# An LSTM with causal attention on one core: keys, values, weights and rows read where they lie, not from staging tiles

## The chip, the core and the metric

One core of a Trainium2 chip. The metric is the device time of one execution of the whole program in microseconds (us). Of the engines, PE is TensorE (its weight loads are listed as PEld), DVE is VectorE, ACT is ScalarE, POOL is GpSimd, and SP is the queue that issues all DMAs here.

## What is computed

Two residual layers on x of shape 2 x 1024 x 256 (batch, positions, features). The first is an LSTM over the 1024 positions, one after the other; the second is causal attention with 16 heads of 16 features, with one extra key and value made from a condition vector, and an output projection.

```
x_proj = x @ Wx + b
def step(carry, xp_t):
    h_bar = xp_t + prev_h @ Wh
    i, f, o = sigmoid(h_bar[:, 0:3H]);  g = tanh(h_bar[:, 3H:4H])
    next_c = f * prev_c + i * g
    next_h = o * tanh(next_c)
x = x + lstm(x)
q, k, v = split(x @ c_attn_w + c_attn_b);  k, v = concat([k_img, k]), concat([v_img, v])
attn = softmax(causal(q @ k.T / sqrt(16)) + mask)
x = x + (attn @ v) @ c_proj_w + c_proj_b
```

## The kernel before, in words

**Stages.** The 1024 positions are cut into 8 blocks of 128 (`ph` in the code, called stage 0 to 7 here). While the LSTM runs through the block of stage s, the attention of block s-1 is computed in its shadow. A stage is 8 bodies (`n`). A body is 16 LSTM steps (`st`) and the attention of one tile: one batch row and 4 of the 16 heads, 8 tiles in all. Stage 0 has no attention; there, PE, DVE and POOL compute the gate inputs `x @ Wx + b` of later positions, in chunks of 64 positions and pieces of 256 columns. After stage 7 a tail of 8 bodies (`last_body`) computes the attention of the last block with no LSTM beside it.

**One LSTM step** is a ring through three engines. PE adds `h @ Wh` into the two gate banks (L485, 40 small matmuls, called `group`), DVE transposes the gates (L1059, L1056, L1062), ACT takes tanh (L885), DVE computes the cell with a custom multiply-add (L1046: four in a step, both operands in `state`), ACT takes tanh again (L893), DVE makes the new h (L1068: two in a step, both operands in `tanh_oc`), and PE starts the next step. L1059 runs once in a step, so the distance of two of its starts is the length of a step. Attention work stands between the steps in each engine's own order, which the code writes out by `st`; nothing is reordered by a scheduler. PE, for one, projects the queries at `st` 2 and the keys at `st` 3 (L643, L644), takes scores for the row maxima at 4 to 8 (L514), multiplies the values at 7 to 9 (L542) and takes the transposed scores at 10 to 15 (L526).

**Staging.** `kv_all` holds keys and values of all 8 tiles in SBUF. PE reads none of it directly: SP copies the tile's keys by DMA to `kst` (L313), its values to `vst` (L337), the tile's weights to `wst` (L327), the rows to `x1st` (L304) and, in stage 0, the positions to `x_st` (L276). New keys are written by ACT to `kst` and then copied by DMA to `kv_all` (L323). POOL copies three small tiles in every body: `bst` (L439, 2 x 256 elements, as soon as the keys are projected), `vimg_st` (L444) and `kimg_st` (L447). From stage 2 on POOL also rounds the old keys of the tile to the type in which PE takes them for the maxima: L435, `kst` to `k_rounded`, 128 x 128 elements for every earlier block, in every body, when the DMA to `kst` has landed; in the tail L462 does it. PE waits on a semaphore for each of these (`wst_in`, `bst_ready`, `kimg_ready`, `k_rounded`, `x1st_in`, `vimg_ready`, `vst_in`).

**Stage 0 on POOL.** `split` (L407 to L414) makes three bf16 parts of each piece of gate inputs, four POOL instructions for a piece; SP stores a chunk to DRAM (L268) and loads it back later, 8 positions at a time (L272).

## Time and profile before

| | us |
|---|---|
| three timed runs | 2596.06, 2598.97, 2601.93 |
| their median | 2598.97 |
| the profiled execution | 2603.3 |
| its span, first to last instruction | 2601.5 |
| PE busy | 2367.6 (91%) |
| DVE busy | 1941.0 (75%) |
| ACT busy | 1109.4 (43%) |
| POOL busy | 289.2 (11%) |
| DMA queues, share of 16 engines | 11.7% + 1.2% + 0.2% |

How to read it: times in the trace are from the start of the span. Stage 0 goes from 39 to 364 us, stages 1 to 7 begin at 364, 655, 935, 1219, 1510, 1802 and 2101 us, and the tail runs from 2409 us to the end. "Idle before" in a row is the time for which the engine did nothing ahead of it, with what ended the wait. The busy share of an engine says little by itself: in the LSTM's ring each engine waits for another in turn, so an engine with a share of 11% lengthens the program if it holds up a link of the ring.

### The profile page before, as it was taken

To read this page: it belongs to the slowest core of one execution; us is meant where nothing else is said; L and a number is where in the kernel's file an instruction comes from. 1 tells how busy PE (TensorE), PEld (TensorE's weight loads), DVE (VectorE), ACT (ScalarE), POOL (GpSimd) and SP (SyncE) were. 2 spreads that over 40 slices of the span, in tenths; PEclk is the share of its full clock that TensorE was granted. 3 is DMA by queue.
4 is the path that set the end of the run, shared out by engine and by line. 5 is a ranking of instruction groups with operands and counts; after the bars stand their busy time and mean duration, and the time that the engine had idled before them with its cause. 6 is when DMAs were issued, how large, how long until landed. Compare 5 with 4: busy or idle time off the path is not lost.

```text
span 2601.5 us, 138937 instructions
## 1 busy us (share of the span) xinstructions
PE 2367.6 (91%) x57464; PEld 1700.0 (65%) x57464; DVE 1941.0 (75%) x15710; ACT 1109.4 (43%) x4931; POOL 289.2 (11%) x527
## 2 busy tenths in 40 slices
PE   4878889999999999999999999999999999999898
PEld 2444466666666666666676666766776777777666
DVE  4777767777777777777777778887788778777443
ACT  1333334444444444444444444444544454454232
POOL 3455430000000000000000000000000000000110
PEclk8999989999999999999999999999999999998899
DMA  4211110000100010110111111111111111111111
GB/s 154 62 51 50 53 53 21 26 24 24 34 30 26 29 33 28 34 34 31 37 36 33 38 40 37 34 42 38 44 39 44 39 47 40 45 46 35 61 70 59
DMA packets 79209, 110.99 MB, mean 43 GB/s; under 512 B 8718, under 2 KB 45966, under 8 KB 78195
## 3 DMA queue, kind: packets, MB, share of 16 engines
q1 hardware_dynamic: 78580, 102.11, 11.7%
q8 instruction: 455, 7.45, 1.2%
q14 instruction: 174, 1.43, 0.2%
HBM read 21.07 MB, written 15.47 MB: 14 GB/s over the span
## 4 chain that ended last, share of the span: by engine, by line
PE 67%; DVE 27%; issue 4%; ACT 2%; DMA 1%; POOL 0%; SPq 0%; DVEq 0%; POOLq 0%
PE gates_ps L485 35%; PE scores_ps L526 12%; DVE products L1046 6%; DVE gates_t L1059 4%; DVE state L1056 4%; DVE gates_t L1062 4%; PE scores_ps L514 2%; DVE q_head L1137 2%; PE misc_ps L643 2%; DVE mx L1035 2%; DVE h_ring L1068 2%; ACT tanh_oc L893 2%; PE misc_ps L644 1%; PE misc_ps L661 1%; PE misc_ps L704 1%
## 5 line engine op out<-in xcount | busy, mean ns | idle before, releaser
L485 PE MATMUL gates_ps<-Wh,h_ring 128*2 128x128 f32 (+1 forms) x40960 | 1112.9, 252 | 35.9 <-DVE h_ring L1068 31.4
L885 ACT ACTIVATE state<-gates_t 128x6 f32<-128x6 f32 x2048 | 436.0, 213 | 1132.4 <-DVE gates_t L1059 1018.9
L485 PEld LDWEIGHTS gates_ps<-Wh,h_ring 128*2 128x2 f32 x40960 | 772.7, 84 | 164.4 <-DVE h_ring L1068 68.0
L1046 DVE CUSTOM_DVE_ANT_1 products<-state 128x4 f32<-128x4 f32 x4096 | 548.2, 171 | 3.2
L1059 DVE STREAM_TRANSPOSE gates_t<-gates_ps 128x96 f32<-128x96 f32 x1024 | 288.4, 282 | 342.5 <-PE gates_ps L485 326.0
L893 ACT ACTIVATE tanh_oc<-state 128x4 f32<-128x4 f32 x2048 | 421.2, 206 | 174.6 <-DVE state L1046 57.5
L1068 DVE SCALAR_TENSOR_TENSOR h_ring<-tanh_oc 128x2 f32<-128x2 f32 x2048 | 364.4, 178 | 164.6 <-ACT tanh_oc L893 146.1
L485 PE MATMUL gates_ps<-xp_st,pick_rows 128*2 128x128 bf16 x8200 | 294.7, 218 | 139.5 <-DVE state L1056 108.4
L1056 DVE STREAM_TRANSPOSE state<-gates_ps 128x32 f32<-128x32 f32 x2048 | 392.9, 192 | 0.0
L526 PE MATMUL scores_ps<-q_head,kst 128*128 128x128 f32 x2304 | 356.0, 291 | 19.6 <-DVE q_head L1137 18.2
L526 PEld LDWEIGHTS scores_ps<-q_head,kst 128*128 128x128 f32 x2304 | 290.0, 192 | 97.3 <-issue 58.6
L1046 DVE DVE_READ_ACCUMULATOR2_ANT state<- 128x1 f32 x4096 | 336.2, 82 | 0.0
L485 PEld LDWEIGHTS gates_ps<-xp_st,pick_rows 128*2 128x2 bf16 x8200 | 124.7, 79 | 316.7 <-issue 253.5
L1062 DVE STREAM_TRANSPOSE gates_t<-gates_ps 128x96 f32<-128x96 f32 x1024 | 283.2, 277 | 3.5 <-PE gates_ps L485 3.5
L1035 DVE TENSOR_REDUCE mx<-scores_ps 128x1 f32<-128x512 f32 (+3 forms) x320 | 161.5, 523 | 0.0
L876 ACT ACTIVATE PT<-scores_ps 128x512 f32<-128x512 f32 (+3 forms) x320 | 146.6, 458 | 5.4 <-PE scores_ps L529 3.8
L447 POOL COPY kimg_st<-KIMG 128x4 f32<-128x4 f32 x56 | 10.4, 185 | 991.8 <-PE misc_ps L536 991.8
L514 PE MATMUL scores_ps<-k_rounded,q_rounded 32*128 32x512 f32 (+3 forms) x320 | 116.6, 430 | 0.3 <-POOL k_rounded L435 0.3
L629 PE MATMUL scores_ps<-Wx,x_st 128*128 128x256 f32 x256 | 90.0, 433 | 0.0
L542 PE MATMUL pv_ps<-PT,vst 128*32 128x128 f32 x2304 | 89.6, 279 | 0.3 <-issue 0.3
L643 PE MATMUL misc_ps<-x,wst 128*128 128x128 f32 x448 | 79.7, 300 | 0.0
L643 PEld LDWEIGHTS misc_ps<-x,wst 128*128 128x128 f32 x448 | 58.4, 190 | 25.0 <-issue 25.0
(143 smaller groups left out, 1892.8 us busy)
## 6 DMA issues: line engine op xcount, KB each, us to landing
wst<-Wqk SPq DMA_DIRECT2D x65, 256.0 KB, 2.4
gate_inputs<-xp_parts SPq DMA_DIRECT2D x51, 256.0 KB
xp_st<-gate_inputs SPq DMA_DIRECT2D x130, 96.0 KB, 2.0
x1st<-x SPq DMA_DIRECT2D x64, 128.0 KB, 2.2
kst<-kv_all SPq DMA_DIRECT2D x24, 256.0 KB, 2.3
vst<-kv_all SPq DMA_DIRECT2D x8, 512.0 KB, 2.9
kv_all<-kst SPq DMA_DIRECT2D x56, 64.0 KB, 1.8
vst<-kv_all SPq DMA_DIRECT2D x8, 448.0 KB, 3.1
```

The source lines that it names most:

```text
L485: last = mm(gp[b][LANES * j:LANES * j + BATCH, lo:hi], lhsT, rhs[:, at + lo:at + hi], start=start, stop=stop, skip_group_check=True, tile_ ...
L514: last = mm(bank[:, 0:nb * BLOCK], q_r[quad(j), :], k_r[quad(j), c * BLOCK:(c + nb) * BLOCK], start=True, stop=c + nb < total, skip_group_ ...
L526: last = mm(o, kst[:, kb * BLOCK:(kb + 1) * BLOCK], q_head[:, j, :], start=True, stop=kb != total - 1, skip_group_check=True)
L643: mm(misc[:, 0:BLOCK], wst[:, which, k, :], X1[cur][:, k, n // TILES, :], start=k == 0, stop=False)
L885: nc.scalar.activation(gates[:, b, :, 0:O_AT].rearrange("p r g -> p g r"), Tsb[b][:, :].rearrange("p (g r) -> p g r", g=O_AT)[:, :, 0:BATC ...
L893: nc.scalar.activation(TOC[b][:, :, :], oc[:, :, b, 0:BATCH], ACT.Tanh).then_inc(tc_done[b], 1)
L1035: return v.reduce_max(mx[:, j, at:at + 1], S[j][:, 0:min(CHUNK, B - c) * BLOCK], AX)
L1046: last = v.tensor_tensor_reduce(out=products[b][:, r, :].rearrange("p (a k) -> p a k", a=2), in0=state[:, now, at:at + 8].rearrange("p (a ...
L1056: v.transpose(state[:, nxt, at:at + LANES], gp[b][:, IFG:HALF]).then_inc(t_done[b], 1)
L1059: v.transpose(Tsb[0][:, :], gp[0][:, 0:IFG]).then_inc(ifg_done[0], 1)
L1062: v.transpose(Tsb[1][:, :], gp[1][:, 0:IFG]).then_inc(ifg_done[1], 1)
L1068: v.scalar_tensor_tensor(ring[:, st, b, :], TOC[b][:, 0, :], 1.0, TOC[b][:, 1, :], ALU.add, ALU.mult).then_inc(h_done[b], 1)
```

## The change

Every staging tile of the list above is gone, with its DMAs, its POOL copies and PE's waits for them. PE takes weights from `Wqk` and `Bqk`, rows from `X1` and `xT`, keys and values from `kv_all`, and the condition's key and value from `KIMG` and `VIMG`. ACT writes new keys straight to `kv_all`. `k_rounded` grows from one tile's keys to those of all 8 tiles (32 KB in each partition), so each block of keys is rounded once, by ACT, when it is made, and POOL's L435 and L462 are gone. To make room, `Wx`, `bx` and the weights of the condition lie in parts of `kv_all` that are free until stage 1. PE waits for the second batch of loads once in stage 0, and ACT waits for POOL's last split ahead of the first `exp`, since both use the tile `PT`. No matmul, no DVE instruction and no ACT instruction is added or removed.

```
-        x_st = sb("x_st", [P, 2, KT, XCH * BATCH])
-        wst = sb("wst", [P, 2, KT, P])
-        bst = sb("bst", [2, 2, P])
-        x1st = sb("x1st", [P, KT, BLOCK])
-        kst = sb("kst", [P, SEQ])
-        vst = sb("vst", [P, PHASES, P])
-        kimg_st = sb("kimg_st", [P, QUADS])
-        vimg_st = sb("vimg_st", [QUADS, P])
+        Wx = kv_all[:, 4, :].rearrange("p (k c) -> p k c", k=KT)
+        bx = kv_all[:, 5, 0:GATES * D]
-        k_r = sb("k_rounded", [P, SEQ], F32R)
+        k_r = sb("k_rounded", [P, BODIES, SEQ], F32R)
...
-                        sp.dma_start(kst[:, 0:(B - 1) * BLOCK], kv_all[:, n, 0:(B - 1) * BLOCK]).then_inc(kst_in, 16)
-                    stage_x(0, next_chunk[0])
-                        sp.dma_start(kv_all[:, n, (B - 1) * BLOCK:B * BLOCK],
-                                     kst[:, (B - 1) * BLOCK:B * BLOCK]).then_inc(k_stored, 16)
-                    sp.dma_start(wst[:], Wqk[:, next_tile]).then_inc(wst_in, 16)
-                    sp.dma_start(vst[:, 0:B, :].rearrange("p k m -> p (k m)"),
-                                 kv_all[:, n, SEQ:SEQ + B * P]).then_inc(vst_in, 16)
...
-                if ph > 1:
-                    pool.wait_ge(kst_in, 16 * (tiles_before(ph, n) - BODIES + 1))
-                    old_keys = (ph - 1) * BLOCK
-                    nc.gpsimd.tensor_tensor(k_r[:, 0:old_keys], kst[:, 0:old_keys],
-                                            zero[:, :].to_broadcast([P, old_keys]), ALU.add).then_inc(k_rounded, 1)
-                pool.wait_ge(misc_ready, misc_use(ph, n, new, old, "k") + 1)
-                nc.gpsimd.tensor_copy(bst[:], Bqk[:, (n + 1) % TILES]).then_inc(bst_ready, 1)
...
-                        if not which:
-                            pe.wait_ge(wst_in, 16 * (T + 1))
-                            pe.wait_ge(bst_ready, T + 1)
                             pe.wait_ge(x1_evac, 2 * BODIES * ph)
                         for k in range(KT):
-                            mm(misc[:, 0:BLOCK], wst[:, which, k, :], X1[cur][:, k, n // TILES, :], start=k == 0, stop=False)
+                            mm(misc[:, 0:BLOCK], Wqk[:, n % TILES, which, k, :], X1[cur][:, k, n // TILES, :], start=k == 0, stop=False)
...
-                        wait(act, k_stored, 16 * T if B < PHASES else 16 * BODIES * (PHASES - 1))
-                        nc.scalar.activation(k_r[:, (B - 1) * BLOCK:B * BLOCK], misc[:, 0:BLOCK], ACT.Copy)
-                        nc.scalar.activation(kst[:, (B - 1) * BLOCK:B * BLOCK], misc[:, 0:BLOCK],
+                        nc.scalar.activation(k_r[:, n, (B - 1) * BLOCK:B * BLOCK], misc[:, 0:BLOCK], ACT.Copy)
+                        nc.scalar.activation(kv_all[:, n, (B - 1) * BLOCK:B * BLOCK], misc[:, 0:BLOCK],
                                              ACT.Copy).then_inc(misc_free, 1)
...
+                    if ph == 1 and not inner(n) and st == 10:
+                        act.wait_ge(xp_split, 4 * PIECES * (2 * BODIES + 1))
```

Where instructions stand, word for word (names of tiles as in the code, `misc_ready` counts what PE has put into the bank `misc_ps`). POOL, the last tile of stage 1 and the first of stage 2, before:

```order
L439 COPY bst<-Bqk 2x256 [waits misc_ready]
L444 COPY vimg_st<-VIMG 4x128 [waits vimg_used]
L447 COPY kimg_st<-KIMG 128x4 [waits misc_ready]
L435 TENSOR_TENSOR k_rounded<-kst,zero 128x128 [waits kst_in]
L439 COPY bst<-Bqk 2x256 [waits misc_ready]
L444 COPY vimg_st<-VIMG 4x128 [waits vimg_used]
```

POOL in the changed kernel, its last instructions, which end stage 0:

```order
L321 TENSOR_TENSOR xp_parts<-PT,zero 128x256 [waits xp_out,xp_add]
L324 TENSOR_TENSOR PT<-PT,xp_parts 128x256 [waits xp_split]
L326 TENSOR_TENSOR xp_parts<-PT,zero 128x256 [waits xp_split]
L328 TENSOR_TENSOR xp_parts<-PT,xp_parts 128x256 [waits xp_split]
L63 UNCONDITIONAL_BRANCH
```

After stage 0 POOL has nothing left. PE at `st` 4 of the same tile of stage 2, between two LSTM steps, before:

```order
L485 MATMUL gates_ps<-Wh,h_ring 2x128 x4
L649 MATMUL misc_ps<-kimg_st,qT 128x4 [waits kimg_ready,misc_free]
L514 MATMUL scores_ps<-k_rounded,q_rounded 128x256 [waits exp_done_0,k_rounded]
L517 MATMUL scores_ps<-tri_h,identh 128x128
L514 MATMUL scores_ps<-k_rounded,q_rounded 128x256 [waits exp_done_0]
```

and in the changed kernel:

```order
L344 MATMUL gates_ps<-Wh,h_ring 2x128 x4
L509 MATMUL misc_ps<-KIMG,qT 128x4 [waits misc_free]
L373 MATMUL scores_ps<-k_rounded,q_rounded 128x256 [waits exp_done_0]
L376 MATMUL scores_ps<-tri_h,identh 128x128
L373 MATMUL scores_ps<-k_rounded,q_rounded 128x256 [waits exp_done_0]
```

PE's matmuls keep their order and shapes; the waits for POOL are gone.

## Rows read from the trace of the kernel before

**Rows 1.** The page: busy time, and granted clock in 40 slices.

```profile
PE 2367.6 (91%) x57464; PEld 1700.0 (65%) x57464; DVE 1941.0 (75%) x15710; ACT 1109.4 (43%) x4931; POOL 289.2 (11%) x527
...
PEclk8999989999999999999999999999999999998899
```

**Rows 2.** Timeline, stage 3 (start us, us, engine line op, count, idle before).

```profile
1117.42 0.28 DVE L1059 STREAM_TRANSPOSE gates_t<-gates_ps 128x96 f32<-128x96 f32 x1 [0.52 <-PE gates_ps L485]
...
1117.61 0.71 PE L643 MATMUL misc_ps<-x,wst 128*128 128x128 f32 x4
...
1119.57 0.28 DVE L1059 STREAM_TRANSPOSE gates_t<-gates_ps 128x96 f32<-128x96 f32 x1 [0.57 <-PE gates_ps L485]
...
1119.76 0.71 PE L643 MATMUL misc_ps<-x,wst 128*128 128x128 f32 x4
...
1120.95 0.39 POOL L439 COPY bst<-Bqk 2x256 f32<-2x256 f32 x1 [4.60 <-PE misc_ps L644]
...
1120.99 0.36 DVE L1068 SCALAR_TENSOR_TENSOR h_ring<-tanh_oc 128x2 f32<-128x2 f32 x1 [0.17 <-ACT tanh_oc L893]
...
1121.88 0.28 DVE L1059 STREAM_TRANSPOSE gates_t<-gates_ps 128x96 f32<-128x96 f32 x1 [0.52 <-PE gates_ps L485]
```

**Rows 3.** Timeline, stage 5: a step with a key rounding in it.

```profile
1587.73 0.28 DVE L1059 STREAM_TRANSPOSE gates_t<-gates_ps 128x96 f32<-128x96 f32 x1 [0.52 <-PE gates_ps L485]
...
1588.76 1.04 POOL L435 TENSOR_TENSOR k_rounded<-kst,zero 128x512 fp32r<-128x512 f32 x1 [6.41 <-DMA kst<-kv_all]
1588.82 1.06 DVE L1068 SCALAR_TENSOR_TENSOR h_ring<-tanh_oc 128x2 f32<-128x2 f32 x2
...
1590.66 0.28 DVE L1059 STREAM_TRANSPOSE gates_t<-gates_ps 128x96 f32<-128x96 f32 x1 [0.78 <-PE gates_ps L485]
```

**Rows 4.** Busy time of L1068 in stages 1, 4, 5, 6, 7 (stretch, length, busy, count, clock).

```profile
364.00:655.00 291.00, 42.92 (x256) 0.98 0.09 27
1219.00:1510.00 291.00, 42.70 (x256) 1.00 0.11 35
1510.00:1802.00 292.00, 47.31 (x256) 1.00 0.12 39
1802.00:2100.00 298.00, 48.57 (x256) 1.00 0.12 41
2100.00:2409.00 309.00, 42.31 (x254) 0.97 0.13 43
```

**Rows 5.** The same of L1046: stages 3, 6 and 7.

```profile
935.00:1219.00 284.00, 66.85 (x1024) 1.00 0.10 32
1802.00:2100.00 298.00, 64.02 (x1024) 1.00 0.12 41
2100.00:2409.00 309.00, 66.72 (x1016) 0.97 0.13 43
```

**Rows 6.** One line's instructions: L1068 (count, then min/median/max ns).

```profile
L1068 DVE SCALAR_TENSOR_TENSOR h_ring<-tanh_oc x2048: 147/161/1282, 40.8 to 2411.9; 128x2 f32<-128x2 f32 x187
```

**Rows 7.** Timeline, stage 7: the seventh tile's first and next tile's first step, a stall between.

```profile
2328.51 0.28 DVE L1059 STREAM_TRANSPOSE gates_t<-gates_ps 128x96 f32<-128x96 f32 x1 [0.48 <-PE gates_ps L485]
...
2337.64 0.73 PE L485 MATMUL gates_ps<-Wh,h_ring 128*2 128x128 f32 x24 [0.91 <-DVE h_ring L1068]
...
2373.60 0.28 DVE L1059 STREAM_TRANSPOSE gates_t<-gates_ps 128x96 f32<-128x96 f32 x1 [0.48 <-PE gates_ps L485]
```

**Rows 8.** Busy time in a stretch of that tile (PE, PEld, DVE, ACT, POOL, clock).

```profile
2335.00:2350.00 15.00, 14.00 (x223) 8.71 (x215) 9.62 (x65) 4.08 (x20) 1.80 (x2) 0.65 0.07 25
```

**Rows 9.** One line's instructions: L500 reads xT in place, L629 a staged copy.

```profile
L500 PE MATMUL scores_ps<-Wx,xT x16: 379/634/795, 14.1 to 19.5; 128*128 128x256 f32 x16
...
L629 PE MATMUL scores_ps<-Wx,x_st x256: 379/483/796, 39.9 to 362.7; 128*128 128x256 f32 x128
```

**Rows 10.** Timeline of the tail: key rounding beside the query update.

```profile
2474.37 1.68 POOL L462 TENSOR_TENSOR k_rounded<-kv_all,zero 128x896 fp32r<-128x896 f32 x1 [1.40 <-PE gates_ps L517]
...
2475.64 1.18 DVE L1183 TENSOR_TENSOR q_head<-qT,misc_ps 32x128 f32<-32x128 f32 x4 [0.48 <-PE misc_ps L772]
```

More of the change, by code:

```diff
@@ L384, in _ @@
             sp.wait_ge(out_stored, 16 * BATCH * PHASES)
-            sp.wait_ge(wst_in, 16 * (BODIES * PHASES + 1))
             sp.wait_ge(xp_out, 16 * PARTS * (CHUNKS + 1))
-            for u in range(2):
-                sp.wait_ge(x_in[u], 16 * (BODIES + 1))
         @block.gpsimd
@@ L417, in _ @@
                 split(c, c + 1, 0)
-            pool.wait_ge(loaded, 16 * len(REST))
-            nc.gpsimd.tensor_copy(bst[:], Bqk[:, 0]).then_inc(bst_ready, 1)
-            def body(ph, n, lstm, new, old):
-                if ph == 0:
-                    for i in range(2 * PIECES):
-                        split(i % PIECES, PIECES * (2 * n + 1) + i + 1, 2 * n + 1 + i // PIECES)
-                if not new:
-                    return
-                first = ph == 1 and not inner(n)
-                if first:
-                    pool.wait_ge(img_made, 1)
-                    nc.gpsimd.tensor_copy(kimg_st[:], KIMG[:, 0]).then_inc(kimg_ready, 1)
-                if ph > 1:
-                    pool.wait_ge(kst_in, 16 * (tiles_before(ph, n) - BODIES + 1))
-                    old_keys = (ph - 1) * BLOCK
-                    nc.gpsimd.tensor_tensor(k_r[:, 0:old_keys], kst[:, 0:old_keys],
-                                            zero[:, :].to_broadcast([P, old_keys]), ALU.add).then_inc(k_rounded, 1)
-                pool.wait_ge(misc_ready, misc_use(ph, n, new, old, "k") + 1)
-                nc.gpsimd.tensor_copy(bst[:], Bqk[:, (n + 1) % TILES]).then_inc(bst_ready, 1)
-                wait(pool, vimg_used, tiles_before(ph, n))
-                if first:
-                    pool.wait_ge(img_made, 3)
-                nc.gpsimd.tensor_copy(vimg_st[:], VIMG[:, n]).then_inc(vimg_ready, 1)
-                pool.wait_ge(misc_ready, misc_use(ph, n, new, old, "img2") + 1)
-                nc.gpsimd.tensor_copy(kimg_st[:], KIMG[:, (n + 1) % BODIES]).then_inc(kimg_ready, 1)
@@ L475, in _ @@
-            last_bodies(last_body)
+            for n in range(BODIES):
+                for i in range(2 * PIECES):
+                    split(i % PIECES, PIECES * (2 * n + 1) + i + 1, 2 * n + 1 + i // PIECES)
         @block.tensor
@@ L530, in scores_t, with image_scores_t, values @@
                 last.then_inc(p2_ready[c // CHUNK], 1)
-            def image_scores_t():
+            def image_scores_t(tile):
                 o = misc[0:QUADS, 0:BLOCK]
-                mm(o, kimg_st[:, :], qT[:, :], start=True, stop=False)
+                mm(o, KIMG[:, tile, :], qT[:, :], start=True, stop=False)
                 mm(o, MT[:, MAX_ROW::LANES], ident[:, :], start=False, stop=True).then_inc(misc_ready, 1)
-            def values(blocks, total):
+            def values(tile, blocks, total):
                 for kb in blocks:
                     for j in range(QUADS):
-                        last = mm(PV[quad(j), 0:BLOCK], vst[:, kb, quad(j)], PT[:, j, kb, :],
+                        last = mm(PV[quad(j), 0:BLOCK], kv_all[:, tile, SEQ + kb * P + LANES * j:SEQ + kb * P + LANES * (j + 1)], PT[:, j, kb, :],
                                   start=False, stop=kb == total - 1, skip_group_check=True,
@@ L647, in body @@
                         open_misc("img1")
[L648 to L651 removed]
+                        if first:
+                            pe.wait_ge(img_made, 1)
+                        mm(misc[:, 0:QUADS], qT[:, :], KIMG[:, n, :], start=True, stop=True).then_inc(misc_ready, 1)
                     if new and st in (4, 5, 6):
@@ L684, in body @@
                         if some:
-                            last = values(some, Bold)
+                            last = values(last_tile, some, Bold)
                             if some[-1] == Bold - 1:
@@ L839, in last_body @@
                     for_max(6)
-                pe.wait_ge(vimg_ready, T + 1)
                 pe.wait_ge(misc_free, last_use(n, "img2") + 1)
-                mm(PV[:, 0:BLOCK], vimg_st[:, :], PTi[:, :], start=True, stop=False,
-                   skip_group_check=True).then_inc(vimg_used, 1)
-                pe.wait_ge(vst_in, 16 * (T + 1))
-                values(range(0, CHUNK), PHASES)
+                mm(PV[:, 0:BLOCK], VIMG[:, n, :], PTi[:, :], start=True, stop=False,
+                   skip_group_check=True)
+                values(n, range(0, CHUNK), PHASES)
                 if start:
@@ L848, in last_body @@
                 pe.wait_ge(exp_done[1], QUADS * (late + 1))
-                values(range(CHUNK, PHASES), PHASES).then_inc(pv_ready, 1)
+                values(n, range(CHUNK, PHASES), PHASES).then_inc(pv_ready, 1)
                 if start:
```

169 lines of the change are left out of this document (39 added, 130 removed).

## The prediction

> **What bounds the kernel now.** I read the page first: PE is busy for 91% of the span and DVE for 75% [rows 1], so neither is simply full, and a share says nothing about the ring. The timeline of a few steps says more. The starts of L1059 are the clock of the program. In stage 3 the step that holds the query projection takes 1119.57 - 1117.42 = 2.15 us, and the next one, with the key projection, 1121.88 - 1119.57 = 2.31 us [rows 2], though PE's work in both is the same four matmuls (0.71 us each time) and one bias product. So in steps without special work the ring of PE, DVE and ACT sets the pace at a little over 2.1 us, and what lengthens one of its DVE links lengthens the program.
>
> The reader is to see what stands in the longer step: POOL's copy L439 runs from 1120.95 to 1121.34, and the second L1068, which makes h, starts at 1120.99 and takes 0.36 us [rows 2] where its median is 0.161 us [rows 6]. It ends when POOL's copy ends. The same at larger size in stage 5: the key rounding L435 runs from 1588.76 to 1589.80, the two L1068 take 1.06 us together, and the step takes 1590.66 - 1587.73 = 2.93 us instead of 2.15 [rows 3]. A POOL instruction of 11% busy time holds up DVE, and DVE is on the chain.
>
> **The change part by part.**
>
> POOL's instructions after stage 0. They are 48 roundings L435, 56 copies of each of the three kinds, and L462 and copies in the tail; all go. The price is read from the lengthening of the two DVE lines of the ring that have both operands in SBUF.
> - L1068: busy time less 0.161 us for each instruction [rows 4, 6]. Stage 1: 42.92 - 41.22 = 1.70; stage 4: 42.70 - 41.22 = 1.48; I take 1.6 for each of stages 1 to 4, which is 6.4, or 0.2 us for each of 32 copies L439, as in rows 2. Stage 5: 47.31 - 41.22 = 6.1. Stage 6: 48.57 - 41.22 = 7.35. Stage 7: 42.31 - 254 x 0.161 = 1.4.
> - L1046: stage 6 is the lowest, 64.02 us for 1024 [rows 5], and I take it as undisturbed. Stage 3: 66.85 - 64.02 = 2.8. Stage 7: 66.72 and eight records short, 0.5, gives 67.2 - 64.0 = 3.2. Together 6.0.
> - How much of it reaches the step: 0.20 us on L1068 made the step 0.16 longer [rows 2], a share of 0.8; in stage 5 about 0.88 us (1.04 less the usual 0.16) made 0.78 [rows 3], a share of 0.9. Sum: 6.4 x 0.8 + (6.1 + 7.35 + 1.4 + 6.0) x 0.9 = 5.1 + 18.8 = 23.9 us. The ends: if all lengthening counts, 27.3; if that of L1046 is nothing but scatter between stages, 5.1 + 13.4 = 18.5.
>
> What is late next in those steps: after the cut each is the projection step with nothing against it, and the neighbour in rows 2 shows it at 2.15 us. I let no step fall below that.
>
> The clock's fall in stage 7. The seventh tile takes 2373.60 - 2328.51 = 45.09 us [rows 7]; the other seven take (309 - 45.1)/7 = 37.7 us, with the length of the stage from rows 4. In it PE stands idle for 0.91 us ahead of 2337.64, released by L1068 [rows 7], and then the granted clock is 0.65 in the mean over 2335 to 2350 [rows 8], so for most of that time the lower of its two levels, 1.2 instead of 2.4 GHz. The excess is 7.4 us, about 1.0 of which is the stall itself (counted above), so the fall cost 6.4. That stall is one of POOL's roundings and goes; I count 6.4. Its ends are 0, if another gap brings the fall about, and 6.4. Of the slices in which the page's clock reads 8 [rows 1], each 65 us long, the 37th is this one; the first is the start, the sixth holds the condition's small matmuls (325 to 390 us) and the 38th the tail's start: the change leaves these as they are.
>
> The waits on PE. Seven semaphore waits of a tile go. The first matmul of the query projection waited for four semaphores and started 1117.61 - 1117.42 = 0.19 us after L1059; that of the key projection waited for one and started 1119.76 - 1119.57 = 0.19 us after it [rows 2]. I take 0; the cover is PE's own running group, and without it the rows could not show a price.
>
> Reading in place. All operands keep their width and their step of one element. L500 reads `xT` in place and L629 its staged copy, and the fastest of each takes 379 ns [rows 9]. I take 0 for all matmuls; the other end is a rival below.
>
> The staging DMAs. Behind them in SP's queue stand only the loads of gate inputs, which wait for PE's steps anyway, and the stores of the rows. I take 0; if transfers slowed anything, it is a gain, and a rival.
>
> Stage 0. POOL's splits stay, PE's and DVE's work stays, and the copies of x that go were not waited for. 0. PE's new wait for the loads comes in the second body of stage 0, at 39 + 325/8 = 80 us, and queued behind it on PE is only the next step; ACT's new wait comes ten steps into stage 1, for a split of stage 0, with the first exp behind it: 0 for both.
>
> The tail. L462 runs from 2474.37 to 2476.05, beside DVE's L1183, which takes 1.18 us for four, as L1183 does without it, since one of its operands lies in PSUM [rows 10]; the bodies there are PE's. 0.
>
> Sum: 23.9 + 6.4 = 30.3 us. Against the profiled execution: 2603.3 - 30.3 = 2573. The three timed runs lie 1.4 to 7.2 us under the profiled one, their median 4.3; part of that may be the very fall of the clock, so I take 3 off and predict **2570 us**.
>
> The Trainium skill, page "SBUF — State Buffer", section "Who interferes with whom", has a rule for this: a DVE instruction with two SBUF inputs and a GpSimd instruction that reads SBUF exclude each other for a whole instruction, the first to start wins, and a DVE instruction with a single SBUF input, outside the fast modes with two ports, is not touched. The trace agrees where it can be read: L1068 is held to the end of L439, and L1183 beside L462 is not. The same section says that DMAs contend with no engine; by that rule the transfers that go are worth nothing, where I leave a few us open.
>
> **The rivals.**
> - *Only the roundings count* (the delay in the key step comes from something else there, say ACT's two writes of the keys). For: it comes in each key step, when ACT writes. Against: L1068 ends with the copy. The 5.1 us of stages 1 to 4 would stay, and 24 x 0.16 x 0.9 = 3.5 of stages 5 to 7: 2570 + 9 = 2579.
> - *The transfers count too.* For: PE's own instructions come by DMA too. Against: in rows 2 and 3 every excess is explained by POOL. A tenth of a us for each of 56 bodies would give 5.6 us more: 2564.
> - *The clock falls elsewhere instead.* The fall followed a gap of 0.91 us, and other gaps remain, in stage 0 and in the tail. One fall more costs 6.4: 2576 to 2583 for one or two.
> - *Slower: reading in place costs PE.* Weights for the scores and values come from a tile of 64 KB a partition instead of a small one. Scores and values each take 8 tiles x 36 key blocks x 4 heads x 2 passes = 2304 matmuls; 30.3 us over 4608 is 6.6 ns, from which on the gain is eaten; at 10 ns more for each the kernel takes 2570 + 46 = 2616. Against: rows 9, and that L500 and L629 agree to the ns.
> - *Nothing moves* (DVE's waiting was slack that ACT or PE fills): 2599. Against: rows 2 and 3, where the step itself is longer.
>
> **How the numbers follow.** Chances: my forecast 0.64, only the roundings 0.08, the transfers too 0.12, falls elsewhere 0.09, slower 0.03, nothing 0.04. The range should leave out no more than 2 in 10: low 2558 (all lengthening counts, 3.4 more, the transfers, 5.6, and 3 of scatter between runs), high 2583 (the low end of the sum, 5.4 less, and one fall of the clock more, 6.4, rounded up). 0.2% of 2599 is 5.2 us, about what a measurement of this kernel can tell from no change. Faster by more than that: 0.94; within: 0.03; slower: 0.03.
>
> **What would show each step.** In the profile after, POOL has no row past 370 us; L1068 is at 41 us in each of stages 1 to 7 and L1046 at about 64; the key step is 2.15 us and like the query step; no step in stages 5 to 7 is over its neighbour tile by 0.8; the granted clock stays at 1.00 in stage 7. PE's fastest and median durations of scores and values are unchanged. The forecast is wrong if the key step stays at 2.31 us, if loads of keys grow, or if stage 0 is no longer about 325 us long.

## The result, and the profile after

| | before | after |
|---|---|---|
| timed runs | 2596.06 to 2604.23 | 2563.97 to 2569.68 |
| their median, us | 2600.45 | 2568.76 |
| profiled execution, us | 2603.3 | 2568.73 |
| its span, us | 2601.5 | 2567.0 |

The ratio of the medians is 0.9875, with a 95% interval of 0.9854 to 0.9896. The forecast was 2570 us.

The page of the changed kernel, the lines that answer to [rows 1]:

```profile
PE 2346.6 (91%) x57464; PEld 1694.9 (66%) x57464; DVE 1911.0 (74%) x15710; ACT 1110.5 (43%) x4931; POOL 175.9 (7%) x278
...
POOL 3445530000000000000000000000000000000000
PEclk8999989999999999999999999999999999999899
```

POOL falls silent in the sixth slice, in which stage 0 ends, and the slice of the clock that read 8 in stage 7 reads 9. The key step of stage 3, against [rows 2] (DVE's L1059 is L906 now, L1068 is L915):

```profile
1039.73 0.28 DVE L906 STREAM_TRANSPOSE gates_t<-gates_ps 128x96 f32<-128x96 f32 x1 [0.52 <-PE gates_ps L344]
...
1041.88 0.28 DVE L906 STREAM_TRANSPOSE gates_t<-gates_ps 128x96 f32<-128x96 f32 x1 [0.57 <-PE gates_ps L344]
...
1043.30 0.16 DVE L915 SCALAR_TENSOR_TENSOR h_ring<-tanh_oc 128x2 f32<-128x2 f32 x1 [0.17 <-ACT tanh_oc L739]
...
1044.03 0.28 DVE L906 STREAM_TRANSPOSE gates_t<-gates_ps 128x96 f32<-128x96 f32 x1 [0.57 <-PE gates_ps L344]
```

The query step and the key step both take 2.15 us; the second L915 is back at 0.16 us. Busy time of L915 in stages 1, 4, 5, 6 and 7, against [rows 4] (stretch, length, busy, count, clock, DMA share, GB/s):

```profile
363.50:652.50 289.00, 41.39 (x256) 0.98 0.04 12
1210.00:1497.00 287.00, 41.16 (x256) 1.00 0.04 10
1497.00:1784.00 287.00, 41.14 (x256) 1.00 0.04 10
1784.00:2075.00 291.00, 41.11 (x256) 1.00 0.04 10
2075.00:2372.00 297.00, 40.81 (x254) 1.00 0.04 10
```

It is the same in every stage now, 256 x 0.161. The same of L893 (before: L1046) in stages 3, 6 and 7, against [rows 5]:

```profile
930.00:1210.00 280.00, 65.09 (x1024) 1.00 0.04 10
1784.00:2075.00 291.00, 63.82 (x1024) 1.00 0.04 10
2075.00:2372.00 297.00, 63.37 (x1016) 1.00 0.04 10
```

Stage 3 keeps 1.3 us over stage 6, so a part of what I had put down to POOL there was a difference between the stages.

**Where the 34.5 us between the two profiled executions lie.** I laid the 1024 distances between two starts of L1059 (L906) side by side, step by step, and sorted them by what stood against DVE in the execution before:

| | forecast | measured |
|---|---|---|
| stages 1 to 7, steps with a POOL instruction across L1046 or L1068 | 23.9 | 26.9 |
| the clock's fall in stage 7 | 6.4 | 6.6 |
| all other steps of stages 1 to 7 | 0 | 2.8 |
| ahead of and in stage 0 | 0 | 0.9 |
| the tail | 0 | -2.7 |
| sum | 30.3 | 34.5 |

Taking a step as held when L1046 or L1068 took over 0.2 us in it beside a POOL instruction, the 26.9 are 6.9 in 45 steps with the bias copy alone, 12.8 in 23 steps with a rounding alone, 6.7 in ten steps with both (eight of them in stage 7) and 0.4 in five others. The copies add 0.155 us to a step at most, so of the 6.7 at least 5.1 are the roundings'. Two rows were not foreseen: 2.8 us gained in steps with no POOL instruction, and 2.7 lost in the tail. The tail's start, before and then after, in busy time by stretch (PE, PEld, DVE, ACT, POOL, clock):

```profile
2409.00:2418.00 9.00, 6.68 (x103) 5.01 (x94) 4.59 (x20) 2.37 (x9) 1.82 (x2) 0.99 0.05 13
2418.00:2438.40 20.40, 16.12 (x52) 10.35 (x53) 7.69 (x16) 2.03 (x7) 2.48 (x4) 0.50 0.25 90
```

```profile
2372.00:2379.40 7.40, 5.73 (x93) 4.52 (x90) 2.47 (x18) 2.72 (x9) 0.00 (x0) 1.00 0.05 16
2379.40:2403.30 23.90, 19.06 (x62) 12.59 (x63) 8.08 (x17) 2.36 (x8) 0.00 (x0) 0.50 0.03 11
...
2440.80:2444.20 3.40, 3.22 (x14) 2.56 (x14) 1.38 (x3) 0.60 (x1) 0.00 (x0) 0.53 0.00 0
...
2505.70:2509.10 3.40, 3.40 (x16) 2.58 (x17) 1.25 (x2) 0.86 (x2) 0.00 (x0) 0.52 0.00 0
```

PE's work is the same, but the clock stays at its lower level for 23.9 + 3.4 + 3.4 = 30.7 us of the tail, where it was 20.5 + 3.4 = 23.9 before (the last 3 us of the span, low in both, are left out).

### The profile page after: what moved, and what is told of

Its sections match the earlier page's. It is cut to its first block, busy times and chain, and to the rows that moved or that the text cites. A ratio compares the mean times of both kernels' runs of the same rounds, so it can differ in the third digit from the quotient of the medians.

```text
span 2567.0 us, 137814 instructions
## 1 busy us (share of the span) xinstructions
PE 2346.6 (91%) x57464; PEld 1694.9 (66%) x57464; DVE 1911.0 (74%) x15710; ACT 1110.5 (43%) x4931; POOL 175.9 (7%) x278
## 4 chain that ended last, share of the span: by engine, by line
PE 68%; DVE 26%; issue 4%; ACT 2%; DMA 1%; POOL 0%; SPq 0%; DVEq 0%; POOLq 0%
PE gates_ps L344 36%; PE scores_ps L385 12%; DVE products L893 6%; DVE gates_t L906 4%; DVE state L903 4%; DVE gates_t L909 3%; PE misc_ps L502 3%; PE scores_ps L373 2%; DVE q_head L984 2%; DVE mx L882 2%; PE misc_ps L503 2%; ACT tanh_oc L739 2%; DVE h_ring L915 1%; PE misc_ps L561 1%; PE misc_ps L518 1%
## 5 line engine op out<-in xcount | busy, mean ns | idle before, releaser
L344 PE MATMUL gates_ps<-Wh,h_ring 128*2 128x128 f32 (+1 forms) x40960 | 1096.4, 251 | 24.2 <-DVE h_ring L915 21.3
L893 DVE CUSTOM_DVE_ANT_1 products<-state 128x4 f32<-128x4 f32 x4096 | 539.3, 169 | 3.2
L906 DVE STREAM_TRANSPOSE gates_t<-gates_ps 128x96 f32<-128x96 f32 x1024 | 288.7, 282 | 336.7 <-PE gates_ps L344 320.3
L915 DVE SCALAR_TENSOR_TENSOR h_ring<-tanh_oc 128x2 f32<-128x2 f32 x2048 | 343.3, 168 | 165.0 <-ACT tanh_oc L739 146.2
L385 PE MATMUL scores_ps<-q_head,kv_all 128*128 128x128 f32 x2304 | 357.7, 292 | 20.2 <-DVE q_head L984 18.8
L385 PEld LDWEIGHTS scores_ps<-q_head,kv_all 128*128 128x128 f32 x2304 | 291.6, 193 | 98.1 <-issue 58.8
L893 DVE DVE_READ_ACCUMULATOR2_ANT state<- 128x1 f32 x4096 | 337.7, 83 | 0.0
L490 PE MATMUL scores_ps<-kv_all,xT 128*128 128x256 f32 x256 | 90.0, 433 | 0.0
L401 PE MATMUL pv_ps<-PT,kv_all 128*32 128x128 f32 x2304 | 88.6, 277 | 0.1
L502 PE MATMUL misc_ps<-x,Wqk 128*128 128x128 f32 x448 | 79.7, 300 | 0.0
L502 PEld LDWEIGHTS misc_ps<-x,Wqk 128*128 128x128 f32 x448 | 58.4, 190 | 25.1 <-issue 25.1
L452 PE MATMUL pv_ps<-tri,ident 128*128 128x128 f32 x320 | 73.6, 312 | 0.0
```

Source lines behind the costliest of these rows:

```text
L344: last = mm(gp[b][LANES * j:LANES * j + BATCH, lo:hi], lhsT, rhs[:, at + lo:at + hi], start=start, stop=stop, skip_group_check=True, tile_ ...
L385: last = mm(o, kv_all[:, tile, kb * BLOCK:(kb + 1) * BLOCK], q_head[:, j, :], start=True, stop=kb != total - 1, skip_group_check=True)
L502: mm(misc[:, 0:BLOCK], Wqk[:, n % TILES, which, k, :], X1[cur][:, k, n // TILES, :], start=k == 0, stop=False)
L893: last = v.tensor_tensor_reduce(out=products[b][:, r, :].rearrange("p (a k) -> p a k", a=2), in0=state[:, now, at:at + 8].rearrange("p (a ...
L906: v.transpose(Tsb[0][:, :], gp[0][:, 0:IFG]).then_inc(ifg_done[0], 1)
L915: v.scalar_tensor_tensor(ring[:, st, b, :], TOC[b][:, 0, :], 1.0, TOC[b][:, 1, :], ALU.add, ALU.mult).then_inc(h_done[b], 1)
```

## The experiments

"Other steps" below is what a step takes over the median of the same step in its stage, for steps 8 and 9, summed over the second to eighth tiles of stages 1 to 7 where it is over 0.12 us. The runs are compared (that without the bias copy with the kernel before too) with the changed kernel's profiled execution, step by step, and with its median of 2568.76 us. The medians come from several groups of runs, in which the kernel before lay between 2598.5 and 2605.1 us, so a difference of two or three us between medians says little by itself, and the readings rest on the steps.

### The transfers put back, with nobody waiting

```
+                    sp.dma_start(x1st, X1[(ph - 1) % 2][:, :, batch, :]).then_inc(x1st_in, 16)
...
+                        sp.dma_start(xT[:, 0, 0:(B - 1) * 64, :].rearrange("p t b -> p (t b)"), kv_all[:, n, 0:(B - 1) * BLOCK]).then_inc(kst_in, 16)
...
+                    sp.dma_start(spare[:, :], Wqk[:, next_tile].rearrange("p a k m -> p (a k m)")).then_inc(wst_in, 16)
...
+                    sp.dma_start(xT[:, 1, 0:B * 64, :].rearrange("p t b -> p (t b)"), kv_all[:, n, SEQ:SEQ + B * P]).then_inc(vst_in, 16)
```

The keys and values go to positions of `xT` that no engine needs any more, weights and rows to tiles that nobody reads. The transfers of the tail are not put back.

> The changed kernel with every staging transfer put back at its old place in SP's queue (x_st in stage 0; x1st, keys, weights, new keys and values in stages 1 to 7), but into tiles that nobody reads, and nobody on PE, ACT or DVE waits for them. Theory A (transfers cost nothing, only POOL's instructions did): 2569 us, as the changed kernel, and all steps of stages 1 to 7 as there. Theory B (the transfers delay PE in the middle of running groups, as in the one step of stage 4 of the kernel before where PE stood still for 0.34 us inside a group and the step took 0.67 us longer): 2569 + 2.8 in stages 1 to 7 (what the step by step comparison leaves outside POOL's steps) + up to 1 in stage 0, so about 2572.5, with single steps lengthened by 0.1 to 0.7 us.

Measured: 2567.75 us (2566.55 to 2569.45). Stages 1 to 7 take 2006.5 us, with 2008.1 in the changed kernel. Of the 1.6 us between them 1.5 lie in the first tile of stage 1 (45.2 and 46.7 us), where the clock is low for 10.2 us here and for 13.7 there. No step's median in stages 1 to 7 moved by over 0.012 us, and other steps are zero; one step outside these, step 11 of the third tile of stage 7, took 0.5 us more, with PE standing still for 0.26 us, and single steps of 0.4 us more stand in the runs with the copy and the fill below as well, so such a stop also comes without any transfer. The transfers cost nothing that shows. Theory B falls, and with it a rival of the prediction.

### POOL's copy put back, and a fill in its place

```
+                    pool.wait_ge(misc_ready, misc_use(ph, n, 1, int(ph > 1 or n > 0), "k") + 1)
...
+                    nc.gpsimd.tensor_copy(bst[:], Bqk[:, (n + 1) % TILES]).then_inc(copied, 1)
```

> The changed kernel with POOL's copy of the bias rows (2 x 256 elements, as soon as the keys are projected) put back in stages 1 to 7, into a tile that nobody reads and waits for. Theory A (POOL's copy holds DVE's L915): the key step is 0.155 us longer in each of 56 bodies, from 2.147 to 2.30 us; 8.7 us in all, 2577.5. Theory C (in the key step something else was late, such as ACT's two writes of the keys or PE's wait for the copy): the step stays at 2.147 us, 2569.

> The same place as in the run with POOL's copy, but POOL fills 2 x 512 elements with zero there: it writes SBUF and reads nothing. Theory A1 (what holds DVE is that POOL reads SBUF): the key step stays at 2.147 us, 2569. Theory A2 (any POOL instruction that touches SBUF holds it): the key step is longer by about what the fill overlaps with L915, 0.15 us or more, 2577 or above. The Trainium skill, page "SBUF — State Buffer", section "Who interferes with whom", states the exclusion for a GpSimd instruction that reads SBUF, so by it A1.

Measured: 2575.14 us with the copy (2572.76 to 2576.34), 2568.52 with the fill (2567.45 to 2569.26). The key step of stage 3 in both, copy first:

```profile
1044.29 0.28 DVE L914 STREAM_TRANSPOSE gates_t<-gates_ps 128x96 f32<-128x96 f32 x1 [0.58 <-PE gates_ps L352]
...
1045.66 0.39 POOL L342 COPY bst<-Bqk 2x256 f32<-2x256 f32 x1 [34.72 <-PE misc_ps L511]
1045.71 0.36 DVE L923 SCALAR_TENSOR_TENSOR h_ring<-tanh_oc 128x2 f32<-128x2 f32 x1 [0.17 <-ACT tanh_oc L747]
...
1046.59 0.28 DVE L914 STREAM_TRANSPOSE gates_t<-gates_ps 128x96 f32<-128x96 f32 x1 [0.52 <-PE gates_ps L352]
```

```profile
1042.80 0.51 POOL L342 MEMSET bst<- 2x512 f32 x1 [34.33 <-PE misc_ps L511]
1042.85 0.16 DVE L923 SCALAR_TENSOR_TENSOR h_ring<-tanh_oc 128x2 f32<-128x2 f32 x1 [0.16 <-ACT tanh_oc L747]
...
1043.58 0.28 DVE L914 STREAM_TRANSPOSE gates_t<-gates_ps 128x96 f32<-128x96 f32 x1 [0.57 <-PE gates_ps L352]
```

A longer POOL instruction, at the same place against the same DVE instruction, holds nothing if it only writes; the copy holds L923 to its end and the step takes 2.30 us. The medians of the key step rise by 0.153 to 0.156 us in all seven stages, and the 56 key steps by 8.45 us together. By the medians the kernel is only 6.4 us slower, and its profiled execution, the fastest of the four, 4.0: there its tail is 3.7 us shorter, with 20.5 us at the clock's lower level instead of 30.7. The rule of the Trainium skill, page "SBUF — State Buffer", section "Who interferes with whom", that only a GpSimd instruction which reads SBUF contends with a DVE instruction with two SBUF inputs, agrees with both rows.

### POOL's roundings put back

```
+                        nc.gpsimd.tensor_tensor(k_old[:, 0:old_keys], kst[:, 0:old_keys],
+                                                zero[:, :].to_broadcast([P, old_keys]), ALU.add).then_inc(key_rounded, 1)
```

> The changed kernel with POOL's rounding of the old keys put back in stages 2 to 7 (and the keys' transfer that starts it), from and into tiles that nobody else uses and nobody waits for. Theory A (the roundings hold DVE's links of the ring): 12.8 us for the steps that held a rounding alone, up to 14 with the steps where it lay beside a copy; without the clock's fall 2582. If the fall of the clock in stage 7 is brought about by such a stall, another 6.6 us: 2588; if it is not, none. Theory C (PE's waiting for the rounded keys was what cost): 2569.

Measured: 2590.01 us (2582.55 to 2597.37, six runs). The profiled execution took 2597.37; its steps with a rounding hold 21.7 us of lengthening, and the clock fell in the second tile of stage 7, which took 7.7 us more, 1.0 of it the stall. It also fell for 3.4 us at the start of stage 5, in a tile that took 2.2 us more with its stalls. DVE, POOL and PE ahead of the fall in stage 7:

```profile
2139.73 1.47 POOL L354 TENSOR_TENSOR k_old<-kst,zero 128x768 fp32r<-128x768 f32 x1 [38.27 <-DMA kst<-kv_all]
...
2140.00 1.22 DVE L936 SCALAR_TENSOR_TENSOR h_ring<-tanh_oc 128x2 f32<-128x2 f32 x1 [0.17 <-ACT tanh_oc L760]
...
2141.27 0.73 PE L365 MATMUL gates_ps<-Wh,h_ring 128*2 128x128 f32 x24 [0.84 <-DVE h_ring L936]
...
2143.04 1.89 PE L365 MATMUL gates_ps<-Wh,h_ring 128*2 128x128 f32 x40
```

and the stretch that follows:

```profile
2143.00:2160.00 17.00, 17.00 (x258) 10.85 (x254) 10.32 (x68) 3.46 (x18) 0.00 (x0) 0.50 0.03 8
```

40 matmuls take 1.89 us where they take 1.05 at the full clock. Another tile than in the kernel before, the same picture: a rounding across L1068's place, a gap on PE of 0.84 us (0.91 in [rows 7]), and 2 us later the clock at half. Theory A holds. My 12.8 to 14 for the steps was too small: it took the ten steps of the kernel before in which a rounding met a copy at 1.2 us, and they hold 6.7, at least 5.1 of it the roundings'. The roundings cost 17.9 to 19.5 us there and 21.7 here, where POOL has no copies to do and starts them at other moments. Theory C falls: nobody waits for these roundings.

The scatter of the runs belongs to this. The changed kernel's four runs lie within 5.7 us; with the roundings six lie within 14.8, and of the 15 runs of the kernel before that were made beside the next group of runs, the fastest took 2593.97 us at a mean granted clock of 0.990 and the slowest 2609.75 at 0.982.

### Part of the change alone: the kernel before without that copy

```
-                nc.gpsimd.tensor_copy(bst[:], Bqk[:, (n + 1) % TILES]).then_inc(bst_ready, 1)
...
-                            pe.wait_ge(bst_ready, T + 1)
...
-                        mm(misc[:, 0:BLOCK], bst[:, which, :], ones_mask[:, n // TILES, mask_at:mask_at + BLOCK],
+                        mm(misc[:, 0:BLOCK], Bqk[:, n % TILES, which, :], ones_mask[:, n // TILES, mask_at:mask_at + BLOCK],
```

> The kernel before with one part of the change alone: PE reads the bias rows in Bqk, and POOL's copy of them, PE's wait for it and nothing else is gone. All staging transfers, POOL's roundings and its other two copies stay. Theory A (that copy holds L1068): the key step falls from 2.30 to 2.147 us in stages 1 to 6, 48 x 0.155 = 7.4 us, and in stages 5 to 7, where it lay against a rounding, some more, 8 to 11 in all: 9 under the kernel before. Rival (the earlier end of that copy lets the next rounding start earlier, at a worse place): less than 5, or nothing. It also tells whether the single lengthened steps of the kernel before that lie against no POOL instruction (2.8 us in all in stages 1 to 7, among them 0.67 us in step 9 of the seventh tile of stage 4) belong to its code: then they are there again, in the same steps; if they are accidents of one execution, they are not.

Measured: 2587.83 us (2586.42 to 2589.67), 10.7 under the 2598.51 of the kernel before beside it, ratio 0.9956 (0.9939 to 0.9972). The key step of stages 1 to 6 is 0.155 to 0.157 us shorter. The roundings, which cost 17.9 to 19.5 us in the kernel before (12.8 in steps of their own and 5.1 to 6.7 where a copy was near), now cost 20.1: freed of the copy, they lie at somewhat worse places, and the rival was right in kind, by 0.6 to 2.2 us. By the steps, POOL costs 20.3 us here and 26.9 in the kernel before, so the copy alone was worth 6.6, under the 8 to 11 expected. The medians show 10.7; the rest is not taken apart by a run, and the profiled execution here had no fall of the clock in the stages, where that of the kernel before had one. Lengthened steps without POOL are there again (2.9 us in stages 1 to 7), but all except one (step 9 of the second tile of stage 2) at other steps than before, so they go with the code and not with one place in it.

### Six deliberate stalls

```
+            for ph in range(2, PHASES):
+                for n in (3,):
+                    pool.wait_ge(misc_ready, misc_use(ph, n, 1, 1, "k") + 1)
...
+                    nc.gpsimd.tensor_tensor(k_old[:, :], xT[:, 0, 0:384, :].rearrange("p t b -> p (t b)"),
+                                            zero[:, :].to_broadcast([P, 768]), ALU.add).then_inc(copied, 1)
```

> The changed kernel with six deliberate stalls: in the fourth tile of each of stages 2 to 7, when the keys are projected, one POOL instruction of the size of the largest rounding (128 x 768, 1.47 us) into a tile that nobody reads. Each should hold the second L915 of the key step to its end, so that PE waits some 0.9 us longer there: 6 x (1.47 - 0.2) = 7 to 8 us. Theory D1 (such a stall brings the clock down wherever it comes): six falls, each 6 to 7 us more, 2569 + 8 + 40 = 2617. Theory D2 (it does so only now and then, as one of 48 roundings did in the kernel before): none to two falls, 2577 to 2590. Theory D3 (the fall in stage 7 had another cause): no fall, 2577.

Measured: 2589.2 us (2578.20 to 2591.42, eight runs). Each of the six steps is 1.25 us longer in the profiled execution, 7.5 us in all. Two of them, side by side (stage 4, then stage 5):

```profile
1327.07 1.47 POOL L342 TENSOR_TENSOR k_old<-xT,zero 128x768 fp32r<-128x768 f32 x1 [282.23 <-PE misc_ps L512]
1327.11 1.45 DVE L924 SCALAR_TENSOR_TENSOR h_ring<-tanh_oc 128x2 f32<-128x2 f32 x1 [0.17 <-ACT tanh_oc L748]
...
1328.61 0.73 PE L353 MATMUL gates_ps<-Wh,h_ring 128*2 128x128 f32 x24 [1.08 <-DVE h_ring L924]
```

```profile
1619.43 1.47 POOL L342 TENSOR_TENSOR k_old<-xT,zero 128x768 fp32r<-128x768 f32 x1 [290.89 <-PE misc_ps L512]
1619.46 1.45 DVE L924 SCALAR_TENSOR_TENSOR h_ring<-tanh_oc 128x2 f32<-128x2 f32 x1 [0.17 <-ACT tanh_oc L748]
...
1620.97 0.73 PE L353 MATMUL gates_ps<-Wh,h_ring 128*2 128x128 f32 x24 [1.08 <-DVE h_ring L924]
```

The same gap of 1.08 us on PE, and the clock fell (2.7 us later) after the one and not after the other; in this execution it fell after two of six, and the tiles with a fall lost 4.2 and 2.8 us more than their stall. That is D2. In the ten profiled executions in which POOL does no more after stage 0 than a bias copy or a fill, no fall stands between the first tile of stage 1 and the tail, although two gaps of 0.83 us stand at the start of stage 5 in each of them. This execution was the fastest of the eight, at a mean clock of 0.987; the slowest had 0.980, so others spent more time at the lower level. Their median lies 12.9 us above what the six stalls alone would give; at 2.8 to 6.6 us for a fall that is, as an estimate, two to five falls, where D2 allowed none to two. So a stall has two prices: its own length, and, now and then, a fall of the clock worth several times as much.

### PE's waits put back, with the transfers and alone

```
+                            pe.wait_ge(wst_in, 16 * (2 + 2 * BODIES + T))
...
+                            pe.wait_ge(kst_in, 16 * (T - BODIES + 1))
...
+                        pe.wait_ge(x1st_in, 16 * (T + 1))
...
+                            pe.wait_ge(vst_in, 16 * T)
```

> The changed kernel with the staging transfers put back into tiles that nobody reads (as in the run with the transfers alone) and in addition PE's waits for them: for the weights ahead of the query projection, for the keys ahead of the maxima, for the rows ahead of the own values, for the values ahead of the products. What is left of the difference to the kernel before are POOL's instructions, ACT's wait and the place from which PE reads. Theory A (the waits are satisfied when PE comes to them and cost nothing): 2568, as with the transfers alone. Theory W (the waits, alone or by what they do to PE's supply of instructions, make the lengthened steps of the kernel before that no POOL instruction explains, 2.6 to 2.9 us in both executions of that code): 2571, with single steps of stages 2 to 7 lengthened by 0.2 to 1 us, PE standing still in a running group.

> The changed kernel with four more waits for each tile on PE, at the places where the run with transfers and waits has them, but on a semaphore of the loads that has long been at its value; no transfers. In that run steps 8 and 9 of stages 1 to 7 were lengthened by 2.3 us in five places (the kernel before: 2.7 us in seven), with the transfers alone by nothing. Theory W1 (more wait instructions on PE, satisfied or not, make them): about 2 us in those steps again, 2570 to 2571. Theory W2 (it takes a wait for a transfer, which PE may reach before it has landed or just as it lands): none over 0.5 us in sum, 2568.

Measured: 2570.16 us (2566.94 to 2572.15) and 2570.24 us (2567.10 to 2573.99). Other steps: 2.3 us in five places with transfers and waits, 1.8 in three with the waits alone. The kernel before has 2.7 in seven, and without its copy 0.9 in two. Of the kernels with PE's waits gone, the changed one and those with the transfers, the copy or the fill have none, that with the roundings 1.1 in one step behind a fall of the clock, the others 0 to 0.5. PE in step 8 of the eighth tile of stage 5, with transfers and waits, and then with the waits alone:

```profile
1768.87 0.28 PE L393 MATMUL gates_ps<-xp_st,pick_rows 128*2 128x128 bf16 x8
...
1769.08 0.49 PE L393 MATMUL gates_ps<-Wh,h_ring 128*2 128x128 f32 x10
...
1770.07 0.83 PE L393 MATMUL gates_ps<-Wh,h_ring 128*2 128x64 f32 x30 [0.49 <-issue]
```

```profile
1768.90 0.29 PE L344 MATMUL gates_ps<-xp_st,pick_rows 128*2 128x128 bf16 x8
...
1769.12 0.49 PE L344 MATMUL gates_ps<-Wh,h_ring 128*2 128x128 f32 x10
...
1770.10 0.84 PE L344 MATMUL gates_ps<-Wh,h_ring 128*2 128x64 f32 x30 [0.50 <-issue]
```

A sum that picks no steps says the same. From the second tile of stage 1 to the last step, the seven profiled executions with neither these waits nor POOL's stalls (the changed kernel, the transfers, the fill, and the four of stage 0 and the tail below) take 1960.7 to 1961.6 us; that with transfers and waits takes 1963.1, that with the waits alone 1962.6.

PE stops after the tenth of 40 matmuls of a running group for 0.5 us, waiting for nothing that the profile shows, and the step takes 2.85 instead of 2.10 us. The two kernels differ in the transfers and in the semaphores that PE waits for, share the number and the places of the waits, and stop at the same matmul. So W1: the waits make it, not the transfers. Each verdict is one execution of its kernel, and no run put other instructions on PE at these places, so it stays open whether it is the waits or merely more instructions there. What PE lacks in such a stop is not shown either; its supply of instructions is a guess. The medians, 1.5 us above the changed kernel, point the same way but lie within the scatter; the verdict rests on the steps.

### The same mechanism in stage 0

Stage 0 was untouched by the change, and has the most of it: POOL's splits stand across the ring in half of its steps. A body takes 40.35 us where 16 steps of 2.104 would take 33.7.

```
+                        nc.scalar.activation(xp_parts[:, (1 + i // PIECES) % 2, part, cols], xps[:, cols],
+                                             ACT.Copy).then_inc(xp_split, 1)
...
-                tt(parts[0], x, zeros, ALU.add).then_inc(xp_split, 1)
...
-                tt(parts[1], x, zeros, ALU.add).then_inc(xp_split, 1)
```

> The changed kernel with stage 0 rearranged by the same mechanism: of the four POOL instructions for each piece of gate inputs, the two roundings go to ACT, each right behind the last tanh of a step, and the two subtractions stay on POOL and follow them, so that they lie between a step's second L915 and the next step's first L893 (1.08 us in which DVE reads nothing from two places in SBUF; a subtraction takes 0.675). xp_parts has two buffers, so that nobody waits for the store. Theory A (POOL's splits lengthen L893 and L915 by 54 us in stage 0): a body of stage 0 falls from 40.35 to the floor of 16 x 2.104 = 33.7, at best 53 us; with some of them still touching, 40 to 50: 2520 to 2530. Rival (ACT's two roundings for each piece delay its own tanh by about 0.1 to 0.2 us in each step): 15 to 25 us of it is lost, 2540.

> The control for the rearranged stage 0: the changed kernel with two buffers for xp_parts alone, so that POOL needs not wait for the store of a chunk; all four instructions of a piece stay on POOL. Theory A (what counts is that POOL's instructions lie against DVE's, wherever they start): POOL starts earlier and collides at other steps, the sum is about the same, 2569 within 5. Rival (part of the 47 us came from the second buffer): 2550 or less.

Measured: 2521.42 us for the rearranged stage 0 (2518.47 to 2524.55), ratio to the kernel before 0.9697 (0.9672 to 0.9723); 2583.99 us for the control (2582.47 to 2586.22). Busy time of the multiply-add line in stage 0: the changed kernel, the rearranged one, the control:

```profile
39.50:363.50 324.00, 103.65 (x1024) 1.00 0.15 44
```

```profile
40.00:318.00 278.00, 64.69 (x1024) 1.00 0.18 52
```

```profile
40.50:382.00 341.50, 117.81 (x1024) 0.99 0.14 42
```

64.69 us is what the line takes in stages without POOL, too. The body falls from 40.35 to 34.5 us and the stage from 324.0 to 278.2. How it looks inside a step (POOL's subtraction between two steps' work of DVE):

```profile
154.77 0.40 ACT L758 ACTIVATE xp_parts<-PT 128x256 bf16<-128x256 f32 x1
...
154.90 0.16 DVE L929 SCALAR_TENSOR_TENSOR h_ring<-tanh_oc 128x2 f32<-128x2 f32 x1 [0.17 <-ACT tanh_oc L742]
155.25 0.67 POOL L326 TENSOR_TENSOR PT<-PT,xp_parts 128x256 f32<-128x256 f32 x1 [1.46 <-ACT xp_parts L758]
155.58 0.28 DVE L920 STREAM_TRANSPOSE gates_t<-gates_ps 128x96 f32<-128x96 f32 x1 [0.52 <-PE gates_ps L347]
```

The control fits neither theory: it is 15 us slower. Freed from waiting for the store, POOL starts each piece at the same two places in the ring, and every other step of stage 0 takes 3.24 us (a body 42.7), where in the changed kernel the lengthened steps take 2.6 to 3.2 us. So where a POOL instruction lies in the ring decides its price. The second buffer by itself gains nothing; whether the rearrangement would get its 47 us without it was not run.

### The clock in the tail

```
+            WARM = {9: 2, 10: 5, 14: 2}
...
+                for _ in range(count):
+                    mm(S[0][:, P:2 * P], ident[:, :], tri[:, :], start=True, stop=True, skip_group_check=True)
```

> The changed kernel with 21 small matmuls, whose results nobody reads, in PE's waits at the start of the tail, where the granted clock falls for 23.9 us from 2379 us on, 1 us after PE stood idle for 0.5 and 1.5 us and worked little in between. Theory E1 (PE's idle time there brings the clock down): the fall is gone or shorter, the tail takes 183 to 188 instead of 195.3 us, and the kernel 2558 to 2562. Theory E2 (the fall comes anyway, or the added matmuls delay the chain that sets the tail's start by what they gain): 2569 to 2573.

> The rearranged stage 0 and the added matmuls at the tail's start together. If the two are independent: 2521.4 - 3.1 = 2518, with a tail of about 190 us. If the clock's falls in the tail go by where the tail begins and not by the added matmuls (in the run with the rearranged stage 0 alone the tail fell for 20.5 us instead of 23.9 without them): 2521.

Measured: 2565.68 us with the matmuls alone (2563.47 to 2566.38), 2517.20 with both (2517.00 to 2519.62), ratio to the kernel before 0.9677 (0.9662 to 0.9691). The tail's start with them:

```profile
2375.00:2391.80 16.80, 15.59 (x151) 12.22 (x151) 6.19 (x23) 3.60 (x13) 0.00 (x0) 1.00 0.07 22
2391.80:2398.60 6.80, 6.80 (x30) 5.75 (x29) 3.69 (x9) 0.00 (x0) 0.00 (x0) 0.52 0.00 0
2398.60:2480.00 81.40, 74.87 (x693) 57.07 (x692) 31.53 (x63) 25.88 (x60) 0.00 (x0) 1.00 0.01 1
```

The fall at the start shrinks from 23.9 us to 6.8 (all falls of the tail together from 30.7 to 13.6) and the tail from 195.3 to 190.3 us. E1 holds in kind and misses in size: it gave 183 to 188 for the tail and 2558 to 2562 for the kernel. The 3.1 us between the medians lie within the scatter of the changed kernel's runs, so the verdict rests on the clock and the tail of one execution. With both changes the kernel is 4.2 us under the rearranged stage 0 alone, with a tail of 189.5 us, so the two are independent as far as the scatter tells (2518 expected, 2521 for the other case). Over the profiled executions without them the tail goes by the time at the lower level: 191.4 and 191.6 us at 20.5 us of it, 192.3 to 192.6 at 23.9, 194.1 at 27.3, 195.2 to 195.3 at 30.7, some 0.36 us for each. By that the 13.6 us of the run with the added matmuls would give 189.0 (an estimate); the 1.3 us above it may be the matmuls' own time.

## Why the prediction was right, and where it was not

- **POOL's instructions, 23.9 forecast, 26.9 measured**, inside the ends of 18.5 and 27.3. Shown by the copy put back (0.154 us in each key step, in all stages) and the roundings put back. The size was off in the lengthening of L1046: 6.0 us from two stages, when roundings also held it in stages 2 and 4 (1.6 us of path). In stages 5 to 7 the two lines gave 16.2 us in the forecast and 18.0 measured. On the other side, 1.3 us of the 2.8 in stage 3 was a difference between stages, and its path is 1.9 us where 2.5 were forecast.
- **The clock's fall in stage 7, 6.4 forecast, 6.6 measured.** That a stall of POOL's making can bring it about is shown by the roundings put back and by the six stalls. The end I gave it, "if another gap brings the fall about", was too narrow: the six equal stalls show that whether it comes differs from one stall to the next and from run to run, so 6.4 was the price of one execution and not of the kernel.
- **The waits on PE, taken at 0.** This step failed. Put back, they are worth about 2 us (1.5 to 2.0 over all steps from the second tile of stage 1 on), as stops of PE in running groups; my reading of two steps of stage 3 looked at where the waits stand and not at what they do to the steps behind. Of the 2.8 us in other steps they are the larger part; the rest stays open.
- **Reading in place, 0.** Right: the median durations of scores and values are the same as from the staged tiles, 275 and 273 ns in both kernels:

```profile
L385 PE MATMUL scores_ps<-q_head,kv_all x2304: 272/275/583, 397.7 to 2558.1; 128*128 128x128 f32 x192
L401 PE MATMUL pv_ps<-PT,kv_all x2304: 269/273/298, 425.9 to 2560.5; 128*32 128x128 f32 x192
```

```profile
L526 PE MATMUL scores_ps<-q_head,kst x2304: 272/275/582, 398.7 to 2592.7; 128*128 128x128 f32 x192
L542 PE MATMUL pv_ps<-PT,vst x2304: 272/273/423, 427.1 to 2595.0; 128*32 128x128 f32 x192
```

- **The staging transfers, 0.** Right, shown by putting back all of stages 0 to 7; those of the tail were not tested.
- **Stage 0, 0.** 0.9 us with what lies ahead of it; over the executions in which its code is the changed kernel's it takes 324.0 to 325.9 us, and 325.1 in the kernel before, so this is scatter.
- **The tail, 0.** Its work did not change, but it took 2.7 us more, by 6.8 us more at the lower level of the clock. This looks like the rival "the clock falls elsewhere instead", at less than half its price, but it can't be put down to the change: in the runs whose tail is the changed kernel's, word for word, the time at the lower level lies anywhere between 20.5 and 30.7 us.
- **The last step, 3 us off because the profiled run of before lay above its median.** Against that run it was not needed: 2603.3 - 34.5 = 2568.8, and the changed kernel's profiled run and median are the same. It made good most of the 4.2 us that the sum was short of, and 1.2 us were left. That the forecast of 2570 comes this close is in this part luck: two errors of 3 to 4 us with opposite signs. By the medians the gain is 31.7 us, by the two profiled executions 34.5.

The rivals: only the roundings count, nothing moves, the transfers count, and reading in place costs, are each refuted by a run or by rows.

## What to carry to other kernels

Look for an engine of a few per cent whose instructions end when an instruction of the bound chain ends. If POOL reads SBUF while a short DVE instruction with two SBUF operands is on the ring, give the work to ACT, or place it where DVE reads one operand; its price is set by where it starts, so moving or freeing one POOL instruction can make another dearer. Count a stall twice, once for itself and once for the clock, and expect the second part as scatter between runs.

## What the runs showed of the hardware that I had not expected

- A POOL fill of 0.51 us across L923 cost it nothing, a POOL copy of 0.39 us over only two partitions cost 0.20 us.
- Gaps on PE of 0.84 to 1.08 us were followed by a fall of the clock in some cases (one rounding in the kernel before, one in the run with the roundings, two of six equal stalls) and not in the others: a gap of 1.02 us in the run without the bias copy and one of 1.09 us in the run with the roundings had none behind them.
- Four waits for each tile on PE, long satisfied, went with steps longer by 0.2 to 0.8 us, PE stopping in the middle of a group of matmuls behind them, at the same matmul in two different kernels; whether other instructions in the place of the waits would do the same was not tried.
